# Layer 0's mixer: the last step of the pseudo-inverse applied to the values of each head, right to left

**Profiler page.** One profiled execution on the slowest core, in us unless ns is written; L12 is line 12 of the kernel. 1 busy time (PEld: TensorE's weight loads), 2 busy tenths in 40 slices (PEclk: granted clock), 3 DMA queues, 4 the chain that ended last, 5 costly groups with the idle time before them and its releaser, 6 DMA issues. The chain is left out here.

```text
span 3374.6 us, 34138 instructions
## 1 busy us (share of the span) xinstructions
PE 2851.6 (85%) x11746; PEld 2014.9 (60%) x11746; DVE 1939.2 (57%) x3154; ACT 1238.3 (37%) x2038; POOL 675.7 (20%) x415
## 2 busy tenths in 40 slices
PE   8897979999769978899995999787979999985622
PEld 3433348888358853577884777556647777743211
DVE  7545463333657852358984544435646767745597
ACT  0123232222348851147883323211236666611210
POOL 2344000000025550035652100000013232200000
PEclk9889879999879989799997999887979999988856
DMA  3201000000069961258994121101323232220100
GB/s 136 84 4 35 7 0 0 0 0 0 26 237 375 387 251 71 79 205 332 386 379 138 48 71 50 66 26 50 113 91 85 78 85 78 76 91 0 41 0 13
DMA packets 105270, 353.80 MB, mean 105 GB/s; under 512 B 13616, under 2 KB 27824, under 8 KB 79920
## 3 DMA queue, kind: packets, MB, share of 16 engines
q1 hardware_dynamic: 87280, 305.92, 24.3%
q0 software_dynamic: 17856, 46.16, 4.9%
HBM read 327.79 MB, written 24.25 MB: 104 GB/s over the span
## 5 line engine op out<-in xcount | busy, mean ns | idle before, releaser
L160 PE MATMUL banks<-pool 128*128 128x256 f32 (+4 forms) x2624 | 722.2, 435 | 37.3 <-PEq L146 17.1
L160 PEld LDWEIGHTS banks<-pool 128*128 128x128 f32 (+2 forms) x2624 | 469.5, 192 | 258.8 <-issue 198.7
L1676 DVE TENSOR_TENSOR f_experts_low<-f_raw,f_experts_high 128x2048 fp32r<-128x2048 f32 x128 | 376.6, 2979 | 86.8 <-ACT f_experts_high L1620 86.8
L1620 ACT CAST f_experts_high<-f_raw 128x2048 fp32r<-128x2048 f32 x192 | 366.7, 1915 | 118.8 <-PE banks L171 106.5
L1532 POOL TENSOR_TENSOR f_experts_low<-f_raw,f_experts_high 128x2048 fp32r<-128x2048 f32 x64 | 327.6, 5121 | 283.2 <-ACT f_experts_high L1620 283.2
L169 PE MATMUL banks<-f_experts_high,f_experts_x_high 128*128 128x512 f32 x544 | 218.7, 402 | 8.6 <-DVE f_experts_low L1676 7.2
L171 PE MATMUL banks<-f_experts_high,f_experts_x_low 128*128 128x512 f32 x544 | 215.3, 396 | 0.0
L170 PE MATMUL banks<-f_experts_low,f_experts_x_high 128*128 128x512 f32 x544 | 214.5, 394 | 0.0
L340 POOL TENSOR_TENSOR x<-x,branches 128x512 f32<-128x512 f32 x16 | 19.7, 1265 | 966.3 <-POOLq L146 966.3
L2467 PEld LDWEIGHTS banks<-g3e_messages,g3e_weighted_one_hots 128*128 128x128 f32 x840 | 159.4, 190 | 81.7 <-issue 67.2
L2467 PE MATMUL banks<-g3e_messages,g3e_weighted_one_hots 128*128 128x256 f32 x840 | 204.1, 379 | 0.0
(11 more groups left out here) (496 smaller groups left out, 5292.0 us busy)
## 6 DMA issues: line engine op xcount, KB each, us to landing
f_raw<-in_f_pieces SPq DMA_DIRECT2D x192, 1024.0 KB, 7.5
pool<-in_f_W SPq DMA_DIRECT2D x32, 512.0 KB, 4.1
pool<-in_m_Wqkv SPq DMA_DIRECT2D x9, 1024.0 KB, 7.9
slot_rows<-xnT SPq DMA_DIRECT2D x2, 3840.0 KB, 19.7
branches<-slot_rows SPq DMA_DIRECT2D x30, 256.0 KB, 7.8
expert_rows<-branches SPq DMA_DIRECT2D x30, 256.0 KB, 8.1
sorted_edge_rows<-branches,dst_i POOLq DMA_INDIRECT x128, 2.1
pool<-in_g_W SPq DMA_DIRECT2D x1, 2048.0 KB, 8.7
```

What stands on the lines that cost most here:

```text
L160: last = nc.tensor.matmul(out, left, right, start=(j == 0), stop=(j == n - 1))
L1620: nc.scalar.copy(flat(high[n % RING][:]), raw[n % RAW][:]).then_inc(high_ready, 1)
L1676: nc.vector.tensor_tensor(flat(low[n % RING][:]), raw[n % RAW][:], flat(high[n % RING][:]).bitcast(F32), ALU.subtract).then_inc(split, 1)
```

**Old kernel.**

| what | value |
| --- | --- |
| median of three runs | 3379.81 us |
| the profiled execution's own time | 3376.39 us |
| span of its trace | 3374.6 us |
| TensorE matmul busy | 2851.6 us (85%), 11746 instructions |
| VectorE busy | 1939.2 us (57%) |
| ScalarE busy | 1238.3 us (37%) |
| matmuls issued by the helper `product` on the landmark pool (line 160, banks<-pool) | 722.2 us busy |
| mean granted clock of TensorE over the span | 0.9 of full speed |

**Computes.**

```python
for _ in range(6):
    xz = x @ z
    z = 0.25 * z @ (13.0 * Id - xz @ (15.0 * Id - xz @ (7.0 * Id - xz)))
...
zav = z @ (attn3 @ v)
```

**Change tried.** The loop runs five steps in place of six. Behind it, TensorE makes XZ once more and ScalarE copies it into A, as before. XZ is symmetric, because Z starts as a multiple of X transposed, so A serves as its own transposed left operand. The rest of the step is not formed: the values are multiplied by XZ, subtracted from 7 times the values, multiplied by XZ again, subtracted from 15 times the values, once more for 13, and then multiplied by Z and by 0.25. Each of the four rounds is 32 matmuls of 64 columns, in two groups of four heads; a group lies in two banks of 256 columns. VectorE makes the mix of a group in one instruction of 128x512 elements. The stage `m0_inverse_values` is gone.

```diff
@@ -854,7 +854,7 @@
 PINV_STEPS = 6
 
 
-def pinv_stage(core, XT, Z, ZT):
+def pinv_stage(core, XT, Z, ZT, y, out):
 
 
     nc = core.nc
@@ -867,12 +867,21 @@
         tops_ready, tops_shared, factor_ready = st.sem("tops_ready"), st.sem("tops_shared"), st.sem("factor_ready")
         chain = st.chain(nc.vector, "vector_chain")
         made, vec, act_ = st.sem("products_ready"), st.sem("vector_results"), st.sem("scalar_results")
+        applied, mixed = st.sem("inverse_terms_applied"), st.sem("inverse_terms_mixed")
 
 
         PE_STEP, V_STEP, A_STEP = 40, 32, 24
+        full, constants = PINV_STEPS - 1, (7.0, 15.0, 13.0)
+        GROUP_HEADS = HEADS // 2
 
         def bank(h):
             return core.bank(h).rearrange("p (c n) -> p c n", c=2)
+
+        def term_banks(n, g):
+            return core.psum[:, 4 * (n % 2) + 2 * g:4 * (n % 2) + 2 * g + 2, 0:GROUP_HEADS * HEAD]
+
+        def group_of(x, g):
+            return x[:, :, g * GROUP_HEADS * HEAD:(g + 1) * GROUP_HEADS * HEAD]
 
         @st.block.gpsimd
         def _(pool):
@@ -897,7 +906,7 @@
             dve.wait_ge(factor_ready, 1)
             for h in range(HEADS):
                 nc.vector.tensor_scalar(ZT[:, h], ZT[:, h], tops[:, 5:6], None, ALU.mult).then_inc(vec, 1)
-            with dve.Fori(0, PINV_STEPS) as s:
+            with dve.Fori(0, full) as s:
                 for h in range(HEADS):
                     dve.wait_ge(act_, s * A_STEP + 8 + h + 1)
                     nc.vector.scalar_tensor_tensor(out=Q[:, h], in0=A[:, h], scalar=-1.0, in1=seven,
@@ -914,13 +923,20 @@
                 for h in range(HEADS):
                     dve.wait_ge(made, s * PE_STEP + 32 + h + 1)
                     nc.vector.tensor_copy(ZT[:, h], bank(h)).then_inc(vec, 1)
+            for n, constant in enumerate(constants):
+                for g in range(2):
+                    dve.wait_ge(applied, 2 * n + g + 1)
+                    nc.vector.scalar_tensor_tensor(out=group_of(out, g), in0=group_of(y, g), scalar=constant, in1=term_banks(n, g),
+                                                   op0=ALU.mult, op1=ALU.subtract).then_inc(mixed, 1)
+            dve.wait_ge(applied, 7)
+            nc.vector.tensor_scalar(group_of(out, 0), term_banks(3, 0), 0.25, None, ALU.mult)
 
         @st.block.scalar
         def _(act):
             act.wait_ge(factor_ready, 1)
             for h in range(HEADS):
                 nc.scalar.activation(Z[:, h], XT[:, h], ACT.Copy, scale=tops[:, 5:6]).then_inc(act_, 1)
-            with act.Fori(0, PINV_STEPS) as s:
+            with act.Fori(0, full) as s:
                 for h in range(HEADS):
                     act.wait_ge(made, s * PE_STEP + h + 1)
                     nc.scalar.copy(A[:, h], bank(h)).then_inc(act_, 1)
@@ -930,6 +946,11 @@
                 for h in range(HEADS):
                     act.wait_ge(made, s * PE_STEP + 24 + h + 1)
                     nc.scalar.activation(Z[:, h], bank(h), ACT.Copy, scale=0.25).then_inc(act_, 1)
+            for h in range(HEADS):
+                act.wait_ge(made, full * PE_STEP + h + 1)
+                nc.scalar.copy(A[:, h], bank(h)).then_inc(act_, 1)
+            act.wait_ge(applied, 8)
+            nc.scalar.activation(group_of(out, 1), term_banks(3, 1), ACT.Copy, scale=0.25)
 
         @st.block.tensor
         def _(pe):
@@ -946,7 +967,7 @@
                                                    core.ident[:])
                 last.then_inc(made, 1)
 
-            with pe.Fori(0, PINV_STEPS) as s:
+            with pe.Fori(0, full) as s:
                 for h in range(HEADS):
                     pe.wait_ge(act_, s * A_STEP + h + 1)
                     pe.wait_ge(vec, s * V_STEP + h + 1)
@@ -964,6 +985,23 @@
                 for h in range(HEADS):
                     pe.wait_ge(act_, s * A_STEP + 24 + h + 1)
                     turn(h, Z)
+            for h in range(HEADS):
+                pe.wait_ge(act_, full * A_STEP + h + 1)
+                pe.wait_ge(vec, full * V_STEP + h + 1)
+                multiply(h, XT, Z)
+            for n in range(4):
+                for g in range(2):
+                    if n == 0:
+                        pe.wait_ge(act_, full * A_STEP + 8 + GROUP_HEADS * (g + 1))
+                    else:
+                        pe.wait_ge(mixed, 2 * (n - 1) + g + 1)
+                    left, right = (ZT if n == 3 else A), (y if n == 0 else out)
+                    for m in range(2):
+                        for j in range(GROUP_HEADS):
+                            h = GROUP_HEADS * g + j
+                            last = product(nc, core, term_banks(n, g)[:, m, j * HEAD:(j + 1) * HEAD],
+                                           [(left[:, h, c, m * P:(m + 1) * P], right[:, c, h * HEAD:(h + 1) * HEAD]) for c in range(2)])
+                    last.then_inc(applied, 1)
 
 
 def layer0_mixer(core, w):
@@ -1036,13 +1074,7 @@
         softmax_stage(core, "m0_attn2", [[(head(qlT, h)[:, i * P:(i + 1) * P], head(klT, h))] for h, i in by_landmarks],
                       LANDMARKS, normal=True, keep=lambda u: ZT[:, by_landmarks[u][0], by_landmarks[u][1], :],
                       turned=lambda u: XT[:, by_landmarks[u][0], :, by_landmarks[u][1] * P:(by_landmarks[u][1] + 1) * P])
-        pinv_stage(core, XT, Z, ZT)
-
-
-        products_stage(core, "m0_inverse_values",
-                       [Tile([(P, h * HEAD, (h + 1) * HEAD, [(ZT[:, h, c, i * P:(i + 1) * P], a3v[:, c, h * HEAD:(h + 1) * HEAD])
-                                                            for c in range(2)]) for h in range(HEADS)], "VA"[i])
-                        for i in range(2)], lambda t, e, ps, chain: copy_out(nc, e, zav[:, t, :], ps))
+        pinv_stage(core, XT, Z, ZT, a3v, zav)
 
 
         by_rows = [(h, i) for h in range(HEADS) for i in range(TILES)]
```

**After the run.** Faster: a run takes 0.98% less time than it did.

The changed kernel takes 3346.89 us (median of four runs, 3345.13 to 3349.0). The kernel before, timed beside it, takes 3381.66 us (3376.33 to 3392.16). The ratio is 0.9902, with a 95% interval of 0.9888 to 0.9917, so the change is worth 28 to 38 us. In thirteen further runs, timed with the experiments, the kernel before has a median of 3376.87 us (3374.3 to 3391.77), and against that one the change is worth 30 us.

The account below looks back on a forecast made before the run. TensorE was taken to bound the kernel where the change acts: 13.86 + 29.32 + 0.93 = 44.1 us in place of 69.34 saves 25.2 us, less about 1 us allowed, giving 3356 us, range 3348 to 3376 us.

Parts of the forecast that it names:

- The main cause: Last step to next stage: three of four wide rounds, the turning of Z, copies and a stage boundary go, saving 25.2 us.
- The wide round that stays: TensorE, last step: one of four wide rounds remains, 55.42 / 4 = 13.86 us.
- Four narrow rounds: TensorE: each has 32 matmuls of 64 columns, like the old products with the values at 7.33 us; four make 29.32 us.
- The last copy and the start of the next stage: Behind the narrow products: 850.40 - 849.47 = 0.93 us, expected to stay.
- leaving the loop into straight code: After the loop: an allowance of about 1 us for going into longer straight code.
- No bubbles between the rounds: VectorE's mix of one group, 0.69 us and a handover, fits under TensorE's 3.67 us on the other group.
- A narrow round costs half of a wide one, not a quarter: TensorE: a quarter of the width costs more than half of the time, 7.33 us against 13.86 us.
- the named danger: Clock halves as narrow rounds begin: 29.32 us become 58.6 us, the saving is spent, the time is 3385 us.
- hidden source: Boundary run's rival: much of the measured 33 us comes from the removed stage; kernel 8 us or more faster; no chance given.
- The step that failed: Whole kernel: the saving was taken from the stretch alone, 69.34 us to 44.1 us, 25.2 us.

**Why the prediction was right, and where it was too high.**

The change was forecast to make the kernel faster by 24 us, to 3356 us, and it made it faster by 28 to 38 us, to 3346.89 us, which is 1.1 us below the range of 3348 to 3376 us. The main cause is as forecast. Three wide rounds, the turning of Z and a stage boundary went, and to the one narrow round that stood behind them, the products with the values, three more came, each half as long as a wide one. In the traces the stretch from the start of the last step to the next stage fell from 69.34 to 43.44 us, so 25.90 us of the saving lie there.

**The terms of the sum.** The wide round that stays was put at 13.86 us and took 13.81 us (792.11 - 778.30). Four narrow rounds were put at 29.32 us, from the one narrow round that the kernel had, and took 28.70 us (820.81 - 792.11). The last copy and the start of the next stage were put at 0.93 us and took 0.93 us. I allowed 1 us for leaving the loop into straight code; nothing of that is seen, as TensorE goes from the loop into the last wide round without a wait.

**No bubbles between the rounds.** VectorE's mix of one group was expected to hide behind TensorE's work on the other. It took 0.69 us and VectorE then waited 2.88 us for the next, while TensorE had no idle time.

**A narrow round costs half of a wide one, not a quarter.** The prediction took this from one row and did not explain it. The runs do: with 128 columns in place of 64 in each narrow matmul, three rounds took the same 21.60 us, and with each narrow matmul cut into two of 32 columns a record still took about 106 ns at clock 1.00, so twice as many matmuls cost about twice the time. The price of a narrow matmul is that of one with its own 128x128 weight load, and the row of loads is full throughout. The Trainium skill, "TensorE: Matmul & The Clock Gate", section "LDWEIGHTS (loading the stationary operand)", puts a load at its number of columns divided by 1.2, in ns. For 128 columns that is about 107 ns, an estimate from the page, and at clock 1.00 the trace agrees in the time from one record to the next, 106 to 112.5 ns. At 0.50 it does not: there it is 213.8 ns, twice the page's figure. The runs do not separate the load itself from another cost that each matmul has once.

**The clock was the named danger.** If it had halved as the narrow rounds began, the time was to be 3385 us. It stayed at 1.00 through all 28.70 us of them. The prediction called these rounds work that leaves much of TensorE idle; in the trace its rows of matmuls and of loads are both full in them. The danger was real, though: with the matmuls cut to 32 columns it fell to 0.50 within the first round and stayed there, a record took 213.8 ns, and the kernel took 3421.37 us, slower than before the change.

**The stage boundary is no hidden source.** With the boundary between the inverse and the products alone taken away and the inverse formed in full, the stretch took 66.93 us and the kernel 3377.54 us, at a ratio of 0.9999 (0.9987 to 1.001).

**The step that failed** was to take everything outside the stretch as the same in every run, and to put all the uncertainty into the stretch. The forecast of 3356 us lies 9.1 us above the measured time. Of these, 0.7 us lie in the stretch (25.90 us saved, 25.2 us forecast), and 1 us is the allowance for leaving the loop. About 3 us are the starting value: 3379.81 us was the median of three runs that lay 16 us apart, and thirteen later runs have a median of 3376.87 us. The other 4 us or so are left for stages that the change does not touch.

The two traces, one of each kernel, differ by 30.3 us: 25.90 us in the stretch, 2.76 us ahead of it, where the code is the same, and 1.77 us in the softmax stage `m0_attn1` behind it (65.63 us before, 63.86 us after); the rest adds up to about -0.1 us. Of the 2.76 us, 2.56 us were there when the first step of the inverse began, at 484.41 us before and 481.85 us after, ahead of everything that was changed. These outer terms differ from trace to trace. In the five traced kernels the last step starts at 781.06, 778.30, 779.90, 781.38 and 780.25 us. Runs of one kernel differ too: the ten with the boundary alone taken away go from 3368.17 us, at a mean granted clock of 0.902, to 3382.21 us, at 0.897. The softmax stage takes 63.86 to 74.11 us for the same instructions, and its length goes with its granted clock. The windows of that stage show the stretch, its length, the busy time of TensorE, its weight loads, VectorE, ScalarE and GpSimd, the granted clock, the DMA share and GB/s. They are, in turn, of the kernel before, with 32 columns, and with the boundary alone taken away:

```profile
850.40:916.03 65.63, 55.77 (x160) 22.04 (x161) 41.51 (x132) 29.29 (x96) 0.00 (x0) 0.87 0.00 1
```

```profile
900.07:963.94 63.87, 54.17 (x160) 21.90 (x161) 41.49 (x132) 29.28 (x96) 0.00 (x0) 0.89 0.00 1
```

```profile
847.18:915.31 68.13, 58.82 (x161) 22.85 (x161) 41.62 (x132) 29.24 (x96) 0.00 (x0) 0.82 0.00 1
```

At 0.89 the stage takes 63.9 us, at 0.87 it takes 65.6, at 0.82 it takes 68.1, and at 0.75 (with 128 columns) 74.1 us. In the changed kernel the clock is 0.50 from the stage's start at 821.74 us to 835 us and 1.00 from 838 to 885 us. With 128 columns it is 0.50 again from 851.58 to 863.58 us and stays at 1.00 only from about 876 us.

What stays open is why the clock of this stage comes back early in one run and late in another. The four timed runs of the changed kernel lie within 4 us of each other at the lower end, at a mean granted clock of 0.901. Three of the four with 128 columns lie some 10 us higher, at 0.897 and 0.898, as the traced execution does; the fourth took 3348.87 us at 0.901. No run was made to tell this apart, so it is not shown that the change keeps these few microseconds for good. Shown for the change itself are the 25.90 us.

**What to carry to other kernels.**

Where a chain of square products is only needed for what it does to a narrow operand, apply it right to left, and price the narrow rounds by the number of matmuls with their own weights, not by their columns: at clock 1.00, 32, 64 and 128 columns here cost 106 to 112.5 ns for a record, and 256 about twice as much. Three narrow rounds more in place of three wide ones, a turning and a boundary gave 25.90 us. Stop before the matmuls get so narrow that the clock falls, as it did here with 32 columns; a TensorE row that looks full does not tell, the granted clock does. When a saving of a few tens of microseconds is forecast, add the run-to-run changes of neighbouring stages whose clock wavers to the range, and take the starting value from more than three runs.

**What the runs showed of the hardware that was not expected.**

A full TensorE does not hold its clock by that alone. With 32 columns for each weight load both of its rows were without a gap (30.00 us busy of 30.00 us), and the granted clock was 0.50, the 1.2 GHz level, from about 801 us to the end of the rounds at 899 us; before it fell, TensorE had done the last 13.82 us of wide products at 1.00 and the first few microseconds of the narrow ones. With 64 columns and the same full rows it stayed at 1.00 for 28.70 us. The Trainium skill, "TensorE: Matmul & The Clock Gate", section "What's actually happening", says that the clock is set "based on how busy the PE has been recently". Taken as the busy rows of a trace, the run with 32 columns disagrees, with rows full for over 90 us at 0.50.

The time of a matmul with its load follows the clock: about 106 ns at 1.00 and 213.8 ns at 0.50 for the same instruction.
